# A four-layer graph network on one core: where the small arrays are loaded, when casts run, who masks 13 tiles

**Trace summary.** The page is one execution under the profiler, slowest core; times in us unless marked ns, Lnnn a source line. Parts: engine busy times, 40 slices in busy tenths (PEclk is TensorE's granted clock), DMA queues, the critical chain, the costliest instruction groups (busy, mean ns, idle before and its releaser), DMA issues.

```text
span 574.6 us, 5985 instructions
## 1 busy us (share of the span) xinstructions
PE 438.2 (76%) x2203; PEld 207.2 (36%) x2208; DVE 384.8 (67%) x549; ACT 282.6 (49%) x365; POOL 182.5 (32%) x153
## 2 busy tenths in 40 slices
PE   0478889999999996678878778670190489999977
PEld 0221222233333335135545455460180312222667
DVE  6768884011101055699999999978849999677555
ACT  0475865622221013787766777722119794555210
POOL 5350553500000003398998898820000000000000
PEclk9995999999999998678999999996556679999989
DMA  5994000000000000000000000000000000000001
GB/s 176 427 420 193 2 0 1 0 1 0 1 0 1 0 1 0 2 1 0 1 0 1 0 2 0 1 0 1 0 1 0 0 0 1 2 0 2 1 1 37
DMA packets 7482, 18.35 MB, mean 32 GB/s; under 512 B 5280, under 2 KB 5408, under 8 KB 5408
## 3 DMA queue, kind: packets, MB, share of 16 engines
q1 hardware_dynamic: 7456, 18.00, 8.0%
HBM read 17.47 MB, written 0.52 MB: 31 GB/s over the span
## 4 chain that ended last, share of the span: by engine, by line
PE 47%; DVE 21%; POOL 16%; ACT 10%; issue 4%; DMA 1%; another core or an unknown queue 0%; ACTq 0%; DVEq 0%; POOLq 0%
PE ps L574 20%; POOL big L255 7%; POOL big L247 5%; PE ps L778 4%; PE ps L836 4%; ACT big L430 4%; POOL big L261 4%; DVE rowmax L938 2%; PE ps L547 2%; PE ps L782 2%; PE ps L769 2%; PE ps L503 2%; DVE ps L1165 2%; PE ps L537 1%; PE ps L742 1%
## 5 line engine op out<-in xcount | busy, mean ns | idle before, releaser
L574 PE MATMUL ps<-big,ht 128*64 128x512 f32 x384 | 84.3, 594 | 0.0
L674 PE MATMUL ps<-big,feat 128*66 128x128 f32 (+3 forms) x368 | 61.1, 315 | 0.0
L503 PE MATMUL ps<-idf,feat 128*64 128x128 f32 (+1 forms) x64 | 12.2, 356 | 53.6 <-DVE feat L889 25.6
L674 PEld LDWEIGHTS ps<-big,feat 128*66 128x66 f32 x368 | 44.4, 139 | 23.6 <-issue 15.9
L247 POOL TENSOR_TENSOR big<-big 128x512 f32<-128x512 f32 x34 | 44.4, 1305 | 24.9 <-ACT big L369 24.9
L957 DVE TENSOR_TENSOR ht<-ps,st 128x512 f32<-128x512 f32 x6 | 4.1, 691 | 69.6 <-PE ps L587 69.6
L439 ACT ACTIVATE big<-ps,st 128x1024 f32<-128x1024 f32 x32 | 35.6, 1113 | 29.2 <-PE ps L769 29.2
L255 POOL TENSOR_TENSOR big<-big,mask 128x512 f32<-128x512 f32 (+3 forms) x39 | 49.1, 1269 | 0.0
L663 PE MATMUL ps<-big 128*128 128x512 f32 (+3 forms) x92 | 44.0, 585 | 6.6 <-DVE big L1061 6.1
L1057 DVE TENSOR_TENSOR big<-big 128x512 f32<-128x512 f32 x34 | 46.9, 1378 | 0.3
L1165 DVE SCALAR_TENSOR_TENSOR ps<-big,st 128x1024 f32<-128x1024 f32 x32 | 41.3, 1292 | 8.2 <-ACT big L439 7.3
(11 more groups left out here) (232 smaller groups left out, 804.1 us busy)
## 6 DMA issues: line engine op xcount, KB each, us to landing
big<-in_adj_t SPq DMA_DIRECT2D x16, 1024.0 KB, 20.5
xs<-in_x SPq DMA_DIRECT2D x1, 512.0 KB, 4.2
out<-xs SPq DMA_DIRECT2D x4, 128.0 KB, 2.0
idf<-in_ident SPq DMA_DIRECT2D x1, 64.0 KB, 3.8
w_sb<-in_w SPq DMA_DIRECT2D x1, 32.0 KB, 2.3
bias_sb<-in_bias SPq DMA_DIRECT2D x1, 32.0 KB, 4.3
sel_sb<-in_sel SPq DMA_DIRECT2D x1, 2.0 KB, 2.4
wkq<-in_w_k SPq DMA_DIRECT2D x1, 2.0 KB, 2.2
```

The costliest lines, as they stand in the source:

```text
L574: last = nc.tensor.matmul(ps[h * D:(h + 1) * D, 6 + n % 2, :], src, attn[:, j, c * CH:(c + 1) * CH], start=(j == 0), stop=(j == T - 1))
L674: return nc.tensor.matmul(ps[0:AUG, bank, (i % TC) * P:(i % TC + k) * P], src, w, start=first, stop=True, skip_group_check=True)
```

**Timings so far.**

- median of 3 runs: 574.83 us (569.59 to 577.1)
- the profiled execution: 576.69 us, span 574.6 us
- TensorE (PE) busy: 438.2 us, 76%, 2203 instructions
- VectorE (DVE) busy: 384.8 us, 67%
- ScalarE (ACT) busy: 282.6 us, 49%
- GpSimd (POOL) busy: 182.5 us, 32%
- L1135, VectorE multiply and max of 128x1024 f32 with an fp8 mask, x30: 1283 ns each
- L307, ScalarE exponential of 128x512, x64: 595 ns each
- L233, GpSimd masking of 128x512, x28: 1096 ns each
- transfers: x 0.5 MB, adjacency 16 x 1 MB, the nine small arrays together under 0.2 MB: about 425 GB/s from 14 to 43 us

**Reference program.**

```python
def _L0_gnn_ref(h, adj, w_k, w_q):
    h = h - h.mean(axis=-1, keepdims=True)
    h = h / jnp.maximum(jnp.linalg.norm(h, axis=-1, keepdims=True), EPS)
    scores = (h @ w_k) @ (h @ w_q).T / jnp.sqrt(jnp.float32(EMB))     # EMB = 8
    a = adj.astype(jnp.float32) * jax.nn.softmax(scores, axis=-1)
    a = a / a.sum(axis=-1, keepdims=True)
    result, fact = a, 1.0
    for i in range(2, K_TAYLOR):                                     # K_TAYLOR = 4
        a = a @ a
        fact = fact * i
        result = result + a / fact
    return result @ h

h = jnp.maximum(_layernorm(x, axis=-1), 0.0)
x = x + _L0_gnn_ref(h, adj, L0_gnn_w_k, L0_gnn_w_q)
# ... then layers 1, 2 and 3 in the same way
```

**Patch.** Three edits. The nine small arrays are issued from ScalarE's queue at its start, so that the adjacency follows x directly on SyncE's. ScalarE's cast of tile 15 no longer stands between exponentials but with its other casts, ahead of the first. For the pairs in `AFTER` (tiles 12 to 15 of chunk 2 and all nine hidden tiles of chunk 3, 13 in all) TensorE's masking product is left out, and VectorE multiplies the exponential by the stored mask plus one: 8 pairs right after its row maxima, 5 after the first call of `pair_turned`. ScalarE's nine corrections of the stored masks begin one step later, after all 13.

```diff
@@ -49,6 +49,7 @@
 
 HIDDEN = (1, 3, 4, 8, 10, 12, 13, 14, 15)
 MASKS = [(c, j) for c in range(NC) for j in range(T) if j not in HIDDEN]
+AFTER = [(c, j) for c in range(2, NC) for j in HIDDEN if c == NC - 1 or j >= T - 4]
 HALF = N // 2
 HT = T // 2
 R2 = 6
@@ -164,7 +165,7 @@
 
         names = """x_in w_in const_set cast_g cast_a cast_v var_ready std_ready feat_ready tr_ready ht_ready
         rep_ready k_rounded q_rounded k_less q_less part_ready gmax_ready gmax_read mcol_ready mrow_ready mrow_set score_ready
-        exp_ready masked_g prod0_ready prod0_read ut_ready t0_ready pad_set brow_ready brow_set held_ready
+        exp_ready masked_v masked_g prod0_ready prod0_read ut_ready t0_ready pad_set brow_ready brow_set held_ready
         t1_ready xt_ready xa_ready gram_ready p_ready invs_ready un_ready ln_ready atn_ready
         w_ready wt_ready wlo_ready wup_ready sum1_done step lift_ready lift2_ready wa_ready wh_ready wh_read wh_set
         best_ready bt_ready m_ready rows_ready row1_set row2_set aggt_ready aggt_set aggt_back z_ready zm_ready pe_ready
@@ -190,11 +191,6 @@
         @block.sync
         def _(sp):
             sp.dma_start(xs[:, :, :], x.rearrange("(t p) f -> p t f", p=P)).then_inc(S["x_in"], 16)
-            for dst, src in ((idf[:, :], ident), (sel_sb[:, :], sel), (wkq[:, 0, :], w_k), (wkq[:, 1, :], w_q),
-                             (w2_sb[0:D, 0:D], w2), (w2t_sb[:, :], w2_t), (a2_sb[:, :], a2),
-                             (w3_sb[0:D, :, :], w3.rearrange("(s k) f -> k s f", s=2)),
-                             (bias_sb[:, :], bias3.partition_broadcast(P))):
-                sp.dma_start(dst, src).then_inc(S["w_in"], 16)
             for j in range(T):
                 sp.dma_start(adj_stage[:, j, :], adj_t[j * P:(j + 1) * P, :]).then_inc(adj_in[j], 16)
             for q in range(NC):
@@ -285,6 +281,11 @@
                 nc.scalar.activation(mask8[:, j, :], adj_stage[:, j, :], ACT.Copy,
                                      bias=-1.0 if j in HIDDEN else 0.0, saturate=False).then_inc(S["cast_a"], 1)
 
+            for dst, src in ((idf[:, :], ident), (sel_sb[:, :], sel), (wkq[:, 0, :], w_k), (wkq[:, 1, :], w_q),
+                             (w2_sb[0:D, 0:D], w2), (w2t_sb[:, :], w2_t), (a2_sb[:, :], a2),
+                             (w3_sb[0:D, :, :], w3.rearrange("(s k) f -> k s f", s=2)),
+                             (bias_sb[:, :], bias3.partition_broadcast(P))):
+                act.dma_start(dst, src).then_inc(S["w_in"], 16)
             cast(1)
             root("var_ready", 1, stat(3), stat(2), "std_ready")
             transposed(0)
@@ -298,8 +299,7 @@
                     nc.scalar.copy(dst[0:KP, h * HALF:(h + 1) * HALF].rearrange("p (b c) -> p b c", b=2),
                                    ps[0:KP, 2 * h:2 * h + 2, :]).then_inc(S["part_ready" if m == 2 else "k_rounded"], 1)
             nc.scalar.preload_act_table_set("exp_and_others")
-            early = [j for j in CAST["a"] if j < T - 1]
-            for j in early[1:]:
+            for j in CAST["a"][1:]:
                 cast(j)
             def weights_0(c, j):
 
@@ -317,8 +317,6 @@
                 else:
                     act.wait_ge(S["cast_a"], CAST["a"].index(j) + 1)
                 weights_0(0, j)
-                if j == T - 3:
-                    cast(T - 1)
             with act.Fori(1, NC) as c:
                 act.wait_ge(S["mrow_ready"], c + 1)
                 nc.scalar.copy(k_part[MROW:KM, bass.ds(c * CH, CH)], ps[MROW:KM, 7, :]).then_inc(S["mrow_set"], 1)
@@ -329,8 +327,10 @@
                 if n >= 2:
                     act.wait_ge(S["t0_ready"], n - 1)
                 nc.scalar.copy(ut_buf[:, n % 2, :], ps[:, 6 + n % 2, :]).then_inc(S["ut_ready"], 1)
-                if n < 5:
-                    for j in HIDDEN[2 * n:2 * n + 2]:
+                if n == 1:
+                    act.wait_ge(S["masked_v"], len(AFTER))
+                if 1 <= n < 6:
+                    for j in HIDDEN[2 * n - 2:2 * n]:
                         nc.scalar.activation(mask8[:, j, :], mask8[:, j, :], ACT.Copy, bias=1.0, saturate=False)\
                             .then_inc(S["mask_ready"], 1)
                 if n == 6:
@@ -545,8 +545,9 @@
                     if 2 * n + h >= 2:
                         pe.wait_ge(S["exp_ready"], 2 * n + h - 1)
                     last = nc.tensor.matmul(ps[:, 4 + h, :], q_part[:, j * P:(j + 1) * P],
-                                            k_part[:, c * CH:(c + 1) * CH], start=True, stop=j not in HIDDEN)
-                    if j in HIDDEN:
+                                            k_part[:, c * CH:(c + 1) * CH], start=True,
+                                            stop=j not in HIDDEN or (c, j) in AFTER)
+                    if j in HIDDEN and (c, j) not in AFTER:
                         if c == 0:
                             who = "v" if j in CAST["v"] else "a"
                             pe.wait_ge(S["cast_" + who], CAST[who].index(j) + 1)
@@ -560,7 +561,9 @@
                 k, pair = 1 + n // 2, n % 2
                 if k == 1:
                     c = 2 * pair + 1
-                    if j in HIDDEN:
+                    if (c, j) in AFTER:
+                        pe.wait_ge(S["masked_v"], AFTER.index((c, j)) + 1)
+                    elif j in HIDDEN:
                         pe.wait_ge(S["exp_ready"], T * c + j + 1)
                     else:
                         pe.wait_ge(S["masked_g"], MASKS.index((c, j)) + 1)
@@ -987,7 +990,19 @@
             dve.tensor_scalar(far, idb[:, :], ABSENT, None, ALU.mult).then_inc(S["far_set"], 1)
             for c in range(NC):
                 row_max(c)
+            def mask_weights(c, j):
+
+                v.wait_ge(S["exp_ready"], T * c + j + 1)
+                e = attn[:, j, c * CH:(c + 1) * CH]
+                dve.scalar_tensor_tensor(e, mask8[:, j, c * CH:(c + 1) * CH], 1.0, e, ALU.add, ALU.mult)\
+                    .then_inc(S["masked_v"], 1)
+
+            for c, j in AFTER[:-5]:
+                mask_weights(c, j)
             for n in range(8):
+                if n == 1:
+                    for c, j in AFTER[-5:]:
+                        mask_weights(c, j)
                 pair_turned(n)
                 if n == 2:
                     add_u(1, 1.0)
```

**Forecast.** VectorE's normalisation was taken to bound the kernel up to about 40 us, then its row maxima, from about 82 us TensorE; cast 1.0 + masking products 2.3 = 3.3 us off 574.8 gave 571.5 us, between 566.5 and 577.0.

**After the run.** The kernel now needs 1.0% less time.

The changed kernel takes 570.84 us (median of 20 executions, 564.68 to 575.08), the kernel before 575.88 us (20 executions, 569.59 to 577.1). The ratio is 0.990, with an interval of 0.988 to 0.992: 1.0% faster, about 5 us. The ratio of 0.990 leaves out six executions of the changed kernel (573.41 us and above, the profiled one among them), as they lie more than 1.5% above its fastest one; by the means of all 20 and 20 the ratio is 0.993, 4.0 us.

A forecast was written before the change was run, and what follows sets the result against it.

The forecast's parts named there:

- The masking products: Scores, where TensorE is nearly full: thirteen products leave TensorE, 0.22 us each, 2.8 us together, counted as 2.3 us off.
- VectorE's masks are hidden: Thirteen maskings on VectorE, about 0.65 us each, 8.5 us in all, fall in time where it idles.
- The cast of tile 15: ScalarE's 1.80 us cast at 65.11 us leaves the chain of waits; counted as 1.0 us off, VectorE also setting the pace.
- The earlier adjacency: Normalisation of x: GpSimd's casts come forward onto other steps; two overlaps before, two expected after, nothing on the sum.
- The small arrays land too late: TensorE's first transposes: small arrays landing at 36 us, 14 us late, make about 586 us; slower by over 2% given 0.04.

**Why the prediction was right, and which of its steps were not.**

The forecast was 571.5 us, a gain of 3.3 us; measured were 570.84 us, against 575.88 before, and a ratio of 0.990, then 0.995 on a second occasion. The range of 566.5 to 577.0 held both. The main cause of the gain is that 13 masking products left TensorE where TensorE sets the pace: this makes the stage of the scores 2.8 us shorter. With this part of the change alone the kernel took 571.3 us, a ratio of 0.992 (0.990 to 0.995); with the loads alone 1.002 (0.9995 to 1.004), with the cast alone 0.999 (0.997 to 1.002). That 571.5 came so close to 570.84 is in part luck: of the 3.3 us forecast, 1.0 was put down to the cast, whose cost I estimate from the trace at 0.3 us, and of the 5 us measured only 2.8 are traced to the change.

- *The masking products, counted with 2.3 us of the 2.8 that 13 x 0.22 gives, as some would turn into waits for exponentials.* Right in mechanism, a little low. TensorE brings each chunk's row maxima into place with four small products, and later starts 20 uninterrupted products with the weights. From the third such set of four to those 20 it took 32.10 us before and 29.29 us after, 2.81 us less, and 29.28 us in a second profile. With 18 products taken out it took 28.21 us, another 1.08 us for five. With the masks moved and nothing else it took 30.88 us, with a granted clock of 0.90 in place of 1.00 from 83 to 98 us; its second half, from the fourth set on, was shorter by the full 1.94 us of its nine products. Of the waits for exponentials hardly any came: between 80 and 125 us TensorE's new waits for them sum to 0.2 us.
- *VectorE's masks are hidden.* Right. They took 0.69 us each by the median, 0.65 expected, and 9.9 us in all, 8.5 expected; the longest took 1.26 us and ran beside GpSimd's masking. TensorE never waited for one.
- *The cast of tile 15, 1.0 us.* This step failed: the cast was worth an estimated 0.3 us, and none that the times show. A cast of 1.80 us stood in the chain of waits, and I allowed that VectorE "also sets the pace there", but still took more than half. With the cast moved and nothing else the ratio was 0.999, and the second set of row-maximum products started at 67.79 us against 67.78. The row maxima and the small steps behind them, two of which were stretched to 0.74 and 1.02 us, were a second chain almost as long: in the kernel before, VectorE's row maximum ended at 66.85 us, and the TensorE products that wait for it started at 67.18 us behind the cast, where 0.05 us after it would have been enough. A chain shows what came last, not by how much.
- *The earlier adjacency, nothing on the sum.* The sum was right, its reason was not. I expected two steps of the normalisation to be stretched by GpSimd's casts, as before. After the change one was stretched fully (2.79 us in place of 1.22), one by 0.3 us, and the second that had been stretched (1.86 us) took 0.18: the transposes began 1.1 us sooner, and 2.0 us were in hand at 37.36 us, 0.9 of them by faster products on TensorE (the first four behind the transposes took 1.88 us, 2.51 before), which need not be the loads' doing: with the cast alone moved they took 1.88 us too. Then a VectorE operation of 0.20 us ran into a cast and took 1.68 us, TensorE's first products followed later, and the row maxima started at 40.23 us against 40.30. With the loads alone the same thing is seen (1.47 us, start at 40.16). In the profile with 18 masks on VectorE it missed the cast, and the row maxima started at 38.81 us. The Trainium skill, "SBUF — State Buffer", section "Who interferes with whom", says of the port pair that VectorE, in a mode that uses two ports, shares with GpSimd: "Whoever issues first gets the shared pair for the whole instruction; the other **fully blocks** (not throttle)." The trace agrees: the operation began 0.27 us behind the cast's start and ended at 39.04 us, 0.06 us after the cast.
- *The small arrays land too late, 586 us.* It did not come true, with little room. Beside the adjacency the two largest of the later ones took 10.7 and 12.6 us from issue to landing, 2.3 and 4.3 before, and the last landed at about 19.0 us, some 2 us before it was waited for. The Trainium skill, "DMA: Bandwidth & Descriptors", section "Queues, rings and completion order", states that a DMA engine goes round the queues that have work, packet by packet; the trace agrees as far as it goes, as the small arrays came through between the adjacency's packets and did not wait for its end near 45 us.

What the parts don't settle is the size beyond 2.8 us. The change measured 2.8 us and 5.7 us of gain by its two ratios, the masks alone 4.4 us. Single executions of the changed kernel lie between 564.68 us, with a mean granted clock of 0.906, and 575.08 us, with 0.889, and stretches after 217 us that no part of the change touches differed by up to 3.2 us between profiles. In the two traces first compared the lead was 1.67 us at 113 us, 0.55 at 413, and 3.7 after the third layer's 32 products, which took 6.74 us before and 3.58 after: at 1.2 GHz and mostly at 2.4. With the masks alone the lead was 0.6 us at 205 us and 5.2 at the end, nearly all of it from those 32 products and the last 160. The fairest pair are the kernel before and the one with 18 masks on VectorE, whose 32 and last 160 products took the same times (6.74 and 15.48 us): there the lead was 6.0 us at the first uninterrupted products with the weights and 6.2 at the end. Of the 6.0, 3.9 are the masking products, and 1.5 the earlier start of the row maxima, as VectorE's small operation missed the cast. That the change leads to a higher clock later on is possible and was not shown. So is the opposite for the loads: in all five profiles with the small arrays on ScalarE's queue the last 160 products took 15.48 to 16.50 us, and 13.88 in two of three without. No run separates that from chance.

**What to carry to other kernels.**

Where an engine is busy 99% of a stretch, work taken from it was worth its full duration here, and 9.9 us of work given to an engine that was idle there cost nothing. At an equal granted clock this can be summed to a tenth of a microsecond: 13 products at the 0.22 us of one row are 2.8 us, and the stretch took 32.10, 32.09 and 32.10 us in three kernels with these products and 29.29, 29.28 and 29.29 us in three profiles without them. Before counting a single step that stands in the chain of waits, look for the chain beside it: at the same place VectorE was 90% busy, and removing a step of 1.80 us was worth an estimated 0.3 us. A lead won early is worth only what reaches the next stage that stays full; follow it operation by operation until then.

**What was not expected of the hardware.**

- A 128x128 bf16 operation of VectorE took 0.20 us alone and 1.68, 1.47 and 1.01 us when it started 0.27, 0.48 and 0.93 us after a GpSimd cast of 1.89 us: each time it ended 0.05 to 0.06 us after the cast. A PSUM-to-SBUF cast of VectorE, running when a GpSimd cast started, was not stretched (1.17 us each), nor was one that started 0.69 us after a GpSimd cast (in the kernel before; two of them in 2.34 us).
- A row maximum, which reads PSUM, took 1.21 to 1.23 us in every one of its 32 uses in the changed kernel, whatever GpSimd did.
- The same 160 products took 13.88 us at 2.4 GHz throughout and 16.5 us where they began at 1.2 GHz, in both cases after 3.4 us in which TensorE had nothing to do; where they began at 1.2 GHz, the clock was back at 2.4 GHz some 5 us into them.
